# One turn of a six-stage software pipeline in a new order on TensorE, ScalarE and VectorE

### Which function is being tuned?

```python
h = tok_table_quantised[x]                       # 64 x 128 x 192
zxbcdt = layernorm(h) @ in_proj_w.T              # z | x, B, C | dt
dt = softplus(zxbcdt[..., -NHEADS:] + dt_bias)   # one step size per head
xBC = silu(causal_conv4(xBC) + conv_b)
y = ssd(x * dt[..., None], dt * A, Bm, Cm) + D[:, None] * x   # one chunk of 128 per sequence
y = y * silu(z)
y = y * rsqrt(mean(y * y) + EPS) * norm_w
h = h + sigmoid(gate1) * (y @ out_proj_w.T) + layernorm(h)
h = h + experts(layernorm(h))                    # common expert by top 1, a second one for dropped tokens
```

### Which lines change?

Nothing is computed differently. On ScalarE the two copies of transposed rows (`from_tp(g1, 1, ...)`) move ahead of `decays(3)` and ahead of `start(6)`, `silus` goes ahead of `rounded`, and the second copy becomes two copies of 64 partitions. TensorE then no longer writes the lower half of that tile with four matmuls of its own. On TensorE the transposes move to earlier places, `step_sums` goes ahead of `project(7)` and `y(3)` behind it, and `cbx(1)` goes ahead of `project(2)`. On VectorE `residual(0)` goes ahead of `softplus`, and `residual(1)` ahead of `pick`.

```diff
--- before.py
+++ after.py
@@ -714,7 +714,9 @@
                     else:
                         act.wait_ge(s_tr1, 2 * g + half + 1)
                         wait(act, s_mm, (XT + ZT) * (g - 1))
-                        nc.scalar.copy((xt_a, xt_b)[half][:, g % 2, :], tp[:, :]).then_inc(s_xt, 1)
+                        for r in ((0,), (0, DB))[half]:
+                            last = nc.scalar.copy((xt_a, xt_b)[half][r:r + rows, g % 2, :], tp[0:rows, :])
+                        last.then_inc(s_xt, 1)
 
                 def copy_side():
 
@@ -761,15 +763,14 @@
                 start(5)
                 exp_logits()
                 with_rest()
+                from_tp(g1, 1, 0)
                 decays(3)
+                silus()
                 if t + 1 < NG:
                     rounded(t + 1)
-
-                silus()
+                from_tp(g1, 1, 1)
                 start(6)
-                from_tp(g1, 1, 0)
                 start(7)
-                from_tp(g1, 1, 1)
                 sum_rows()
 
             rounded(0)
@@ -911,8 +912,8 @@
                     if g2 is None:
                         return
                     p = g2 % 2
-                    if m == 0:
-                        pe.wait_ge(s_xt, 2 * (g2 + 1))
+                    if m < 2:
+                        pe.wait_ge(s_xt, 2 * g2 + 1 + m)
                     if m < 2:
                         wait(pe, s_zc, ZT * (g2 - 1) + m + 2)
                     elif m - 2 < XT:
@@ -963,8 +964,6 @@
                     for j in range(GS):
                         src = xn[:, j, c0:c0 + rows] if k == 1 else hr[:, g % 2, j, D + c0:D + c0 + rows]
                         last = nc.tensor.transpose(tp[0:rows, j * L:(j + 1) * L], src, ident[:, :])
-                        if k == 1 and half == 1:
-                            last = mmul(tp[DB:P, j * L:(j + 1) * L], src, ident[:, :], start=True, stop=True)
                     last.then_inc((s_tr1, s_tr2)[k - 1], 1)
 
                 def prefixes():
@@ -987,9 +986,9 @@
                 project(1)
                 seg(1)
                 y(0)
+                cbx(1)
 
                 project(2)
-                cbx(1)
                 to_tp(g5, 2, 0)
                 project(3)
                 to_tp(g5, 2, 1)
@@ -1002,17 +1001,17 @@
                 side_back()
                 project(5)
                 out_product(0)
+                to_tp(g1, 1, 0)
                 seg(3)
                 y(2)
 
                 project(6)
                 cbx(3)
                 out_product(1)
-                to_tp(g1, 1, 0)
+                to_tp(g1, 1, 1)
+                step_sums()
                 project(7)
-                to_tp(g1, 1, 1)
                 y(3)
-                step_sums()
                 prefixes()
 
             pipeline(body)
@@ -1354,13 +1353,13 @@
 
                 weights(2)
                 conv(4)
+                residual(0)
                 softplus()
-                residual(0)
                 y(2)
 
                 weights(3)
+                residual(1)
                 pick()
-                residual(1)
                 stats2()
                 if t + 1 < NG:
                     clip(t + 1)
```

### What did one profiled run look like?

One profiled execution on the slowest core, in us unless ns is written; L12 is line 12 of the kernel. 1 busy time (PEld: TensorE's weight loads), 2 busy tenths in 40 slices (PEclk: granted clock), 3 DMA queues, 4 the chain that ended last, 5 costly groups with the idle time before them and its releaser, 6 DMA issues.

```text
span 1267.9 us, 20676 instructions
## 1 busy us (share of the span) xinstructions
PE 1013.1 (80%) x5877; PEld 648.9 (51%) x5878; DVE 713.8 (56%) x2218; ACT 576.6 (45%) x1184; POOL 507.2 (40%) x598
## 2 busy tenths in 40 slices
PE   1687787778888898788888752899978897799995
PEld 0234454444455454444555541677756675576764
DVE  3467886868779878788879522666611111121121
ACT  2357765656566767466666310322323232233330
POOL 5122324423442444143322422333365656754453
PEclk9789998989979999899999765999987898999998
DMA  5400006325513643253112341334121211112220
GB/s 136 137 13 14 28 11 39 17 22 39 38 7 32 38 27 28 22 38 26 16 11 27 26 50 26 98 91 127 48 54 35 53 41 50 47 50 60 58 60 21
DMA packets 49630, 55.76 MB, mean 44 GB/s; under 512 B 23532, under 2 KB 41800, under 8 KB 49556
## 3 DMA queue, kind: packets, MB, share of 16 engines
q1 hardware_dynamic: 28148, 19.60, 17.6%
q0 software_dynamic: 16768, 30.12, 9.6%
q10 hardware_dynamic: 4640, 5.13, 1.5%
HBM read 35.01 MB, written 20.97 MB: 44 GB/s over the span
## 4 chain that ended last, share of the span: by engine, by line
PE 45%; DVE 22%; issue 10%; another core or an unknown queue 9%; ACT 9%; DMA 2%; POOL 1%; ACTq 1%; DVEq 1%; SPq 0%; POOLq 0%
DVE xbc L1231 10%; PE mm L923 6%; PE mm L927 4%; PE mm L1047 4%; PE mm L1043 4%; PE misc L938 3%; PE cx L1059 3%; PE yb L1059 3%; PE sg L1043 3%; PE tp L965 3%; ACT rows_s L661 2%; PE tp L967 2%; PE sg L843 2%; PE tp L893 2%
## 5 line engine op out<-in xcount | busy, mean ns | idle before, releaser
L1231 DVE SCALAR_TENSOR_TENSOR xbc<-mm,cw,xbc 128x508 f32<-128x508 f32 (+2 forms) x240 | 175.2, 741 | 53.2 <-ACT xbc L636 44.2
L923 PE MATMUL mm<-xt_a,win_a 128*128 128x512 f32 x256 | 161.8, 718 | 45.3 <-DVE xbc L1231 36.3
L796 ACT ACTIVATE ht<-mm,b1s 128x256 f32<-128x256 f32 x102 | 44.9, 474 | 268.3 <-PE sg L1047 161.0
L453 POOL TENSOR_TENSOR ybuf<-ybuf,zs 128x384 f32<-128x384 f32 x64 | 64.5, 1008 | 196.4 <-DVE ybuf L1264 196.3
L515 POOL DMA_INDIRECT xg<-hr_dram,ids x80 | 78.5, 982 | 113.7 <-DVE res L1527 62.6
L534 POOL DMA_INDIRECT out_dram<-osb,ids_s x80 | 83.5, 1044 | 99.8 <-DVE osb L1537 78.0
L1537 DVE TENSOR_TENSOR osb<-cx,res 128x192 f32<-128x192 f32 x40 | 14.3, 357 | 191.9 <-remote 98.9
L636 ACT ACTIVATE xbc<-mm,cb,cw 128x512 f32<-128x512 f32 x80 | 58.8, 775 | 124.7 <-PE mm L927 108.2
L1043 PE MATMUL mm<-fx_a,w1a_t 128*128 128x256 f32 x240 | 85.8, 441 | 16.6 <-ACT fx_b L785 8.8
L938 PE MATMUL misc<-wo,ybuf 128*128 128x192 f32 x384 | 76.0, 351 | 27.6 <-DVE hr L1279 26.8
L938 PEld LDWEIGHTS misc<-wo,ybuf 128*128 128x128 f32 x384 | 66.4, 202 | 43.5 <-DVE hr L1279 30.8
(11 more groups left out here) (232 smaller groups left out, 2144.3 us busy)
## 6 DMA issues: line engine op xcount, KB each, us to landing
hr_dram<-hr SPq DMA_DIRECT2D x16, 768.0 KB
w2s<-in_w2c_dram SPq DMA_DIRECT2D x4, 576.0 KB
w2s_u<-in_w2u_dram ACTq DMA_DIRECT2D x4, 576.0 KB
w1a<-in_w1c_dram SPq DMA_DIRECT2D x4, 384.0 KB
w1a_u<-in_w1u_dram ACTq DMA_DIRECT2D x4, 384.0 KB
xg<-hr_dram,ids POOLq DMA_INDIRECT x80
out_dram<-osb,ids_s POOLq DMA_INDIRECT x80
gath<-in_table_dram,gidx POOLq DMA_INDIRECT x64
```

The lines of the kernel that those rows point to most:

```text
L453: nc.gpsimd.tensor_tensor(ybuf[:, p, :, js], ybuf[:, p, :, js], zs[:, p, :, js], ALU.mult).then_inc(s_y2, 1)
L923: mmul(mm[m % 2][:, :], win_a[:, column(m):column(m) + P], xt_a[:, p, :], start=True, stop=False)
L1231: ins = stt(out=dst_[:, :, back:L], in0=src[:, :, 0:L - back], scalar=cw[:, m, TAPS - 1 - back:TAPS - back], in1=dst_[:, :, back:L], op0=A ...
```

### What were the times without the change?

| what | value |
|---|---|
| launches, us | 1285.72, 1289.58, 5030.52 |
| profiled execution, us | 1269.89 |
| its span, us | 1267.9 |
| granted TensorE clock, mean | 0.908 |
| TensorE matmul busy | 1013.1 us (80%) |
| VectorE busy | 713.8 us (56%) |
| ScalarE busy | 576.6 us (45%) |
| GpSimd busy | 507.2 us (40%) |

### What happened to the run time?

New time over old: 0.975, so faster.

| | before | after |
|---|---|---|
| median launch, us | 1279.82 (10 launches) | 1244.40 (10 launches) |
| profiled execution, us | 1269.89 | 1250.42 |
| its span, us | 1267.9 | 1248.5 |
| granted TensorE clock, mean | 0.908 | 0.890 |

The ratio is 0.975 (95% interval 0.971 to 0.979): 32 us less, 27 to 37. It leaves out launches over 1.5% above the fastest of the same kernel, among them two of 1606.86 and 5030.52 us before the change, so it stands for a little less than the 35 us between the medians. With ten launches instead of three the kernel before has a median of 1279.82 us. The two profiled executions lie only 19 us apart, since that of the kernel after is one of its slower ones and that of the kernel before one of its faster.

The account below looks back on a forecast made before the run. VectorE alone was taken to bound the first stage's turn: 1.00 + 0.81 = 1.8 us of its waits, times 16 turns, is 29 us; with small effects both ways, 1289.6 - 27 = about 1263 us, range 1242 to 1283 us.

Parts of the forecast that it names:

- VectorE alone bounds a full turn: First stage: rows of sums ready some 5 us earlier, more than VectorE needs, so only its own waits are gained.
- The sum, 1.8 us for each of 16 turns: VectorE's waits at the turn's start, 1.00 us for decays and 0.81 us for the first projection, go: 29 us.
- What is given back: New small waits, such as TensorE's for the later one-hot in prefixes, take back about what better absorbed stalls bring.
- such stalls would be absorbed better: Stalls of other engines, which now reach VectorE at once, should be absorbed a little better; no size of its own.
- Cutting the chain twice: Chain through all engines from softplus to decays(0): two cuts make the rows of sums ready some 5 us earlier.
- the first cut: On VectorE, the residual no longer follows softplus, which takes about 4 us of small operations out of the chain.
- the second cut: The rows of sums are made without waiting for the copies behind project(7); no size of its own.
- off the path: Half a microsecond of TensorE and some ScalarE time per turn are saved, but off the path.

### Why was the prediction right, and where it was right by luck?

The prediction said 1263 us, 27 us or 2.1% less than the median it had, with a range of 1242 to 1283 us; measured were 1244.4 us, a ratio of 0.975 (0.971 to 0.979), about 32 us. The direction and the size of the gain came out. Of the 19 us between 1263 and 1244.4 about 10 lie in the base: 1289.58 us was the median of three launches, one of them of 5030.52 us, and ten gave 1279.82. That the gain came so near to 27 us is in part luck: two terms were too small, and they had opposite signs.

**The main cause.** The new order shortens the chain from the copies of transposed rows over projection, rows of sums and decays, and VectorE loses its waits for that chain: in ten full turns from 40.7 to 12.8 us (decays 10.9 to 0, projections 24.8 to 12.8, TensorE's `cx` 3.0 to 0, prefixes 2.0 to 0), while its own work over the launch stayed at 713 us. In the turns that fill the pipeline VectorE waited some 55 us before and 27 us after, and 13.9 us were gained before the full turns began. 7.0 of them came in the first turn, where the first projection left PSUM at 32.91 in place of 39.91 us. There the experiments separate the parts by the first read of the side values: VectorE's new order alone brought 0.2 us, the row copies alone 2.7 us, the new order on TensorE and ScalarE (copies included) 6.3 us. In the profiled executions the first stage ended 20.9 us earlier in all, and by ten launches each the gain is 32 us.

A rival is TensorE's own work, as busy as VectorE in the full turns: it fell by 10.8 us there, as much as the turns. But with the new row copies alone TensorE's work fell further, by 18.8 us, and the time didn't change (0.997), and VectorE's order alone, with TensorE's work as before, made the kernel 1.2% faster.

**That VectorE alone bounds a full turn: right in a quiet turn only.** The prediction read that the chain would be some 5 us shorter and that only VectorE's waits would come out of it. In one quiet turn of each kernel the rows of sums were ready 20.9 us after the side values were read (390.75 to 411.68 us) before and 15.6 us (576.17 to 591.80 us) after: 5.3 us sooner. The ten full turns became 10.7 us shorter together, 1.1 us each. In a quiet turn after the change VectorE works from the end of one turn into the taps of the next without a break, where it had waited 1.00 and 0.81 us. On the average of the full turns it isn't full, though: it stood for 78 of 427.7 us before and still for 70 of 417.0 us after.

**The sum, 1.8 us for each of 16 turns: right in total, wrong in its parts.** In the ten full turns the waits that the term stands for fell by 27.9 us, 2.8 a turn, more than the 1.8 read from one quiet turn. The waits for the side values took 20.8 us back. And the sum priced the filling and the emptying turns like full ones, at 1.8 us each. The filling turns brought 13.9 us, and the emptying turns took 3.7 us longer than before.

**What is given back: far too small.** The prediction let small new waits take a few microseconds, where TensorE waits for the one-hot of the router ahead of the prefixes above all. TensorE did stand there, 14.7 us in all, but VectorE's wait for the prefixes went to nothing. What took time back was VectorE's wait for the side values, in the full turns from 20.0 to 40.8 us, behind breaks in TensorE's stream inside a run of products without a semaphore: 6.1 us was the longest there, 9.4 us the longest of the stage. The prediction had hoped that such stalls would be absorbed better. How much of the 20.8 us the change itself caused is open: these waits also came to 54.0 us with the new row copies alone, which took the same time as the kernel before, and to 31.6 us with the new order on TensorE and ScalarE alone.

With the store and the gather of each turn cut to a fraction, in both kernels, the change was worth 50.7 us a launch (ratio of the two ratios 0.959, with both intervals about 0.95 to 0.97) in place of 32 (0.971 to 0.979). So the turn's own DMA traffic limits what the new order brings, though the two intervals barely part. Which turns lose most by it can't be told from one trace each: the ten full turns gained 13.0 us with little traffic and 10.7 with all of it. Traffic isn't needed for a break: one of 6.91 us came while the DMA engines were 2% busy.

The Trainium skill, "Runtime: NRT & Kernel Launch", in Instruction fetch mechanics, says that each engine's code is streamed by a DMA queue of its own in blocks of 256 instructions and that the cost of a block's end is mostly hidden. The traces show packets of 16 KB on a queue of instructions, about 1.7 us each on the average, and two of them, of 6.2 and 7.8 us, that lay over breaks of 6.11 and 6.91 us. There the cost wasn't hidden. In the longest break, of 9.38 us, no such packet was under way, so what TensorE lacked in that one is open.

A break costs more than its length: in the stretch of the break of 9.38 us and up to 200 us the granted clock is 0.50 to 0.51, the lower of its two levels (1.2 GHz), and the projection right after it takes 2.07 us for two matmuls, where two such took 1.13 us at 1.00 (at 36.07 us, same trace). This agrees with the Trainium skill, "TensorE: Matmul & The Clock Gate", in "What's actually happening": an idle TensorE is throttled and activity lifts that.

**Cutting the chain twice: half right.** The prediction named the residual ahead of softplus and the early rows of sums as the two cuts. VectorE's order alone gave a ratio of 0.988 (0.984 to 0.992), so the first cut works. It is smaller than the 4 us of small operations that the prediction gave it: in a quiet turn before the change the operations of softplus stood ahead of the residual from 396.01 to 399.05 us, 3.0 us. With TensorE's step sums put back behind `project(7)` and `y(3)` the changed kernel kept its time (0.977, 0.970 to 0.984), so their place on TensorE isn't the second cut: ScalarE comes to them 3.4 us after they are done, busy with its own list. The order on TensorE and ScalarE does count as a whole, with 0.980 (0.971 to 0.989) by itself. Which of its moves carries it was not taken apart further. Whether the two halves add up or overlap isn't settled either.

**TensorE's four matmuls "off the path": wrong in the reason.** The prediction put them at half a microsecond of TensorE's time beside the chain. Without them the transposes of the second half take 0.6 us in a turn (from 585.01 us) where they took 2.4 us (405.57 to 408.01 us), and they lie ahead of the row copy and the step sums. Without them and with one copy more, the kernel before ran as long as ever (0.997, 0.992 to 1.002). Its trace shows them on the path to the turn's start, though: in ten full turns the waits for the decays fell from 10.9 to 1.0 us and those for projections from 24.8 to 14.5 us, and the waits for the side values rose from 20.0 to 54.0 us.

### What carries over to other kernels?

A chain that is made 5 us shorter is worth, in a full turn of a software pipeline, at most the idle time that it causes on the busy engines; here the full turns gained 1.1 us each. Size that idle time from the totals over all full turns: one quiet turn showed 1.8 us, and the mean that went was 2.8. Price the turns that fill and empty the pipeline by themselves: here the filling turns alone brought 13.9 of 20.9 us. Take the base from enough launches. And a piece that brings nothing alone, like the row copies, may have been taken back elsewhere: compare the tables of waits before calling it useless.

### What did the runs show of the hardware?

A run of TensorE matmuls with no semaphore among them stood for up to 9.4 us, while the DMA engines were 83 to 93% busy. Making the 768 KB store an eighth didn't help. With the gather of table rows small too, the changed kernel's breaks fell from 40.2 to 19.0 us, the kernel before's from 18.7 to 14.9 us. One of 6.91 us came while the DMA engines were 2% busy. Two breaks, of 6.11 and 6.91 us, fell together with a 16 KB packet on a queue of instructions that took 6.2 and 7.8 us, where the average was 1.7 us.
